# A graph network on one core: the sheaf's one-hot row in PSUM, four pairs to a transpose, and one flat form of the node products

### What does this kernel compute?

```python
xs, xd = x[src], x[dst]
def reflection(a, b):
    h = relu(concatenate([a, b], axis=1) @ W1.T + b1)      # 32 -> 64
    return h @ W2.T + b2                                    # 64 -> 16
F_s, F_d = householder(reflection(xs, xd)), householder(reflection(xd, xs))
L_sd = -einsum('eki,ekj->eij', F_s, F_d)
coef = deg_inv_sqrt[src] * deg_inv_sqrt[dst]
msg_s = coef[:, None] * einsum('eij,ej->ei', L_sd, xd)
msg_d = coef[:, None] * einsum('eji,ej->ei', L_sd, xs)
out = x - zeros_like(x).at[src].add(msg_s) - zeros_like(x).at[dst].add(msg_d)
```

### Which lines change?

In the sheaf, `DirectSums` is given a PSUM bank in which a copy of the index row and the one-hot rows lie, as it already was in the product layer. To make room, transposes and hidden layer share one two-bank tile and the vectors have a bank of their own. Four of a group's five pairs are transposed at once (128 columns in, 128 partitions out) and the fifth by itself; the hidden layer is five products, each with first weights that are zero outside the 32 rows of its pair, and the ScalarE copy moves 128 x 256 in place of 32 x 640. TensorE now transposes group q+1 ahead of the hidden layer of group q, and no longer waits for the copy of group q+1 ahead of the vectors of group q. `node_linear` and `packed_linear` become one flat function with a `pack` argument; the five products that were loops are flat with `pack` 1 and read their inputs without staging copies.

```diff
-def node_linear(k, name, src, w, out, K, M):
...
-            def _(v):
-                def stage_group(n, b, first=False):
-                    if not first:
-                        v.wait_ge(transposed, n - 1)
-                    v.tensor_copy(stage[b][:, :, :], src[:, cols(n, GRP), :]).then_inc(staged, 1)
...
-                with v.Fori(0, groups // 2 - 1) as j:
-                    stage_group(2 * j + 2, 0)
-                    evacuate(2 * j, 0)
-                    stage_group(2 * j + 3, 1)
-                    evacuate(2 * j + 1, 1)
-                evacuate(groups - 2, 0)
-                evacuate(groups - 1, 1)
...
-
-
-def packed_linear(k, name, src, w, out, K, M):
-
-    pack, most = P // K, 4
+def node_linear(k, name, src, w, out, K, M, pack):
+
+    most = 4
+    room = 512 // (512 // (pack * M))
     columns = [(at, min(pack, NT - at)) for at in range(0, NT, pack)]
     batches = [columns[n:n + most] for n in range(0, len(columns), most)]
     with ExitStack() as st:
         c = Ctx(k.nc, st)
+        if pack > 1:
+            whole = src.rearrange("p t f -> p (t f)")
...
-                    v.tensor_copy(out[:, first:first + count, :],
-                                  pO[n % 2][:, 0:count * M].rearrange("p (g m) -> p g m", m=M)).then_inc(evacuated, 1)
+                    if count % pack == 0:
+                        v.tensor_copy(out[:, first:first + count, :].rearrange("p (e g) m -> p e g m", g=pack),
+                                      pO[n % 2][:, 0:len(batch) * room].rearrange("p (e r) -> p e r", r=room)
+                                      [:, :, 0:pack * M].rearrange("p e (g m) -> p e g m", m=M)).then_inc(evacuated, 1)
+                    else:
+                        v.tensor_copy(out[:, first:first + count, :],
+                                      pO[n % 2][:, 0:count * M].rearrange("p (g m) -> p g m", m=M)).then_inc(evacuated, 1)
...
                     for e, (at, count) in enumerate(batches[n]):
                         mm = pe.transpose(pT[n % 2][0:count * K, e * P:(e + 1) * P],
-                                          src[:, at:at + count, :].rearrange("p g f -> p (g f)"), k.ident[:, :])
+                                          src[:, at, :] if count == 1 else whole[:, at * K:(at + count) * K],
+                                          k.ident[:, :])
                     mm.then_inc(transposed, 1)
...
                     for e, (at, count) in enumerate(batches[n]):
-                        mm = pe.matmul(pO[n % 2][:, e * pack * M:(e * pack + count) * M], tT[n % 2][0:count * K, e, :],
+                        mm = pe.matmul(pO[n % 2][:, e * room:e * room + count * M], tT[n % 2][0:count * K, e, :],
                                        wide[0:count * K, 0:count, :].rearrange("p g m -> p (g m)"),
                                        start=True, stop=True)
                     mm.then_inc(product, 1)
...
-        pairT = c.sb(name + "_pairT", [2 * D, 2, GRP * P // 2])
-        hid = c.sb(name + "_hid", [P, 2, GRP * P // 2])
-        both = c.ps(name + "_pTV", [P, 1024])
-        pT, pV = both[0:2 * D, 0:GRP * P], both[:, GRP * P:GRP * P + GRP * 2 * D]
-        pH = c.ps(name + "_pH", [P, 2, 512])
-        sums = DirectSums(c, name + "d", wide)
+        pairT = c.sb(name + "_pairT", [P, 2, P])
+        hid = c.sb(name + "_hid", [P, GRP * P])
+        mid = c.ps(name + "_pHT", [P, 1024])
+        pH, pT = mid[:, 0:GRP * P], mid[:, GRP * P:GRP * P + 2 * P]
+        pV = c.ps(name + "_pV", [P, GRP * 2 * D])
+        sums = DirectSums(c, name + "d", wide, c.ps(name + "_near", [P, 512])[:, :])
...
-        HALF = GRP * P // 2
+        STACK = P // (2 * D)
...
                     def transpose(n):
                         pe.wait_ge(paired, n + 1)
                         pe.nop(nofuse=True)
+                        pe.transpose(pT[:, 0:P], pair[:, 0:STACK, :, :].rearrange("p g n d -> p (g n d)"),
+                                     k.ident[:, :])
+                        pe.transpose(pT[0:2 * D, P:2 * P], pair[:, STACK, :, :].rearrange("p n d -> p (n d)"),
+                                     k.ident[:, :]).then_inc(transposed, 1)
+
+                    def hidden_layer(n):
                         for g in range(GRP):
-                            mm = pe.transpose(pT[:, g * P:(g + 1) * P],
-                                              pair[:, g, :, :].rearrange("p n d -> p (n d)"), k.ident[:, :])
-                        mm.then_inc(transposed, 1)
-
-                    def hidden_layer(n):
-                        pe.wait_ge(copied, n + 1)
-                        for h in range(2):
-                            mm = pe.matmul(pH[:, h, 0:HALF], w1[:, :], pairT[:, h, :], start=True, stop=True)
+                            mm = pe.matmul(pH[:, g * P:(g + 1) * P], w1[:, g % STACK, :], pairT[:, g // STACK, :],
+                                           start=True, stop=True)
                         mm.then_inc(hidden, 1)
 
                     def vectors(n):
                         pe.wait_ge(relued, n + 1)
-                        flat = hid[:, :, :].rearrange("p a q -> p (a q)")
                         for g in range(GRP):
-                            mm = pe.matmul(pV[:, g * 2 * D:(g + 1) * 2 * D], flat[:, g * P:(g + 1) * P], w2[:, :],
+                            mm = pe.matmul(pV[:, g * 2 * D:(g + 1) * 2 * D], hid[:, g * P:(g + 1) * P], w2[:, :],
                                            start=True, stop=True)
                         mm.then_inc(vectored, 1)
                     def group_step(q, d=None, half=0):
+                        pe.wait_ge(copied, i * NG + q + 1)
+                        transpose(i * NG + q + 1)
                         hidden_layer(i * NG + q)
-                        transpose(i * NG + q + 1)
                         if d is not None:
                             sums.tensor(pe, i - 1, d, half)
-                        pe.wait_ge(copied, i * NG + q + 2)
                         vectors(i * NG + q)
                     transpose(i * NG)
                     group_step(0)
@@ -1675,10 +1604,13 @@
                             group_step(2 * m + (1 + half), 2 * m + half if direct_before else None, half)
                     with pe.Fori(DC + 1, NG - 1) as q:
                         group_step(q)
+                    pe.wait_ge(copied, i * NG + NG)
                     hidden_layer(i * NG + (NG - 1))
                     pe.wait_ge(evacuated, i * NG + (NG - 1))
                     vectors(i * NG + (NG - 1))
                 sums.tensor_first(pe)
+                pe.matmul(pT[:, :], sums.oh_lo[0][:, :], wide[0][:, 0:2 * P // D, :].rearrange("p t d -> p (t d)"),
+                          start=True, stop=True)
                 chunk(0, False)
                 with pe.Fori(0, PAIRS) as j:
...
@@ -1691,12 +1623,12 @@
             def _(a):
                 def copy(n):
                     a.wait_ge(transposed, n + 1)
-                    a.activation(pairT[:, :, :].rearrange("p a q -> p (a q)"), pT[:, 0:GRP * P],
+                    a.activation(pairT[:, :, :].rearrange("p a q -> p (a q)"), pT[:, :],
                                  ACT.Copy).then_inc(copied, 1)
 
                 def relu(n):
                     a.wait_ge(hidden, n + 1)
-                    a.activation(hid[:, :, :], pH[:, :, 0:HALF], ACT.Relu, bias=b1[:, 0:1]).then_inc(relued, 1)
+                    a.activation(hid[:, :], pH[:, :], ACT.Relu, bias=b1[:, 0:1]).then_inc(relued, 1)
 
                 def chunk(i, b, j):
                     copy(i * NG)
...
             with ExitStack() as s4:
                 gat_normalise(k, "g1n", agg, k.x, pself, H1, D, Ctx(nc, s4))
-            node_linear(k, "g1b", agg[:, :, 0:H1 * D], w1d[:, :], h1, H1 * D, H1 * C1)
+            node_linear(k, "g1b", agg[:, :, 0:H1 * D], w1d[:, :], h1, H1 * D, H1 * C1, 1)
             with ExitStack() as s4:
                 tmp = Ctx(nc, s4).sb("g1_tmp", [P, NT, H1 * C1])
                 selu(k, "g1s", h1, tmp, b1[:, :])
-            node_linear(k, "g1c2", h1, w2[:, :], h2, H1 * C1, C2 + 2)
+            node_linear(k, "g1c2", h1, w2[:, :], h2, H1 * C1, C2 + 2, 1)
 
 
...
+            node_linear(k, "g2f", agg[:, :, 0:C2], wf[:, :], y, C2, D, 1)
 
         def residual(v, ch):
...
@@ -2325,19 +2257,24 @@
     tab = k.dram("tab5", [NP, D + 1])
     with ExitStack() as st:
         c = Ctx(nc, st)
-        w1 = c.sb("s_w1", [2 * D, 2, HID])
+        STACK = P // (2 * D)
+        w1 = c.sb("s_w1", [P, STACK, 2, HID])
         b1 = c.sb("s_b1", [2 * HID, 1])
         w2 = c.sb("s_w2", [2 * HID, 2, D])
         b2 = c.sb("s_b2", [P, 2 * D])
         xd = c.sb("s_xd", [P, NT, D + 1])
         direct = c.sb("s_direct", [P, NT, D])
         agg = c.sb("s_agg", [P, NT, D])
-        vector_block(k, "sz", lambda v, ch: ch(v.memset(w2[:, :, :], 0.0)))
+
+        def clear(v, ch):
+            ch(v.memset(w2[:, :, :], 0.0))
+            ch(v.memset(w1[:, :, :, :], 0.0))
+        vector_block(k, "sz", clear)
```

(53 more changed lines are left out.)

### What did one profiled run look like?

The page is one execution under the profiler, slowest core; times in us unless marked ns, Lnnn a source line. Parts: engine busy times, 40 slices in busy tenths (PEclk is TensorE's granted clock), DMA queues, the critical chain, the costliest instruction groups (busy, mean ns, idle before and its releaser), DMA issues. The chain is left out here.

```text
span 41936.7 us, 262604 instructions
## 1 busy us (share of the span) xinstructions
PE 15099.1 (36%) x70057; PEld 11032.3 (26%) x70057; DVE 16010.6 (38%) x34392; ACT 2525.6 (6%) x3815; POOL 20266.5 (48%) x20275
## 2 busy tenths in 40 slices
PE   1111101111110455544455551344334343357774
PEld 0111101000010344433444441222222222135553
DVE  2333354332235444444444441233323232434444
ACT  0000000000000000000000000001000000023331
POOL 5555522555552443343443335546654656456553
PEclk5555555555555666666666665666666666667776
DMA  2000022110103000000000001000000000100001
GB/s 44 13 13 13 13 66 62 21 21 19 21 21 106 21 19 21 20 20 18 19 21 21 21 18 11 9 8 12 12 9 11 10 11 10 48 15 14 14 14 47
DMA packets 1118836, 945.85 MB, mean 23 GB/s; under 512 B 610300, under 2 KB 1061524, under 8 KB 1093524
## 3 DMA queue, kind: packets, MB, share of 16 engines
q1 hardware_dynamic: 469732, 706.32, 5.6%
q0 software_dynamic: 646368, 201.76, 4.2%
q10 hardware_dynamic: 1872, 28.29, 0.2%
HBM read 506.74 MB, written 428.17 MB: 22 GB/s over the span
## 5 line engine op out<-in xcount | busy, mean ns | idle before, releaser
L1224 POOL DMA_INDIRECT messages<-se_M,se_rstage x2625 | 2993.3, 1140 | 3663.4 <-DVE se_M L1613 2676.6
L558 POOL DMA_INDIRECT g2g_G<-tab,g2g_stage x3125 | 2954.9, 946 | 2556.3 <-DMA maxes<-g2g_S 1292.7
L558 POOL DMA_INDIRECT g1g_G<-tab,g1g_stage x3125 | 2954.6, 945 | 2396.1 <-issue 1569.9
L558 POOL DMA_INDIRECT c1c_G<-tab,c1c_stage x2125 | 2220.5, 1045 | 3337.7 <-DMA scan<-c1c_G 2552.3
L558 POOL DMA_INDIRECT c2c_G<-tab16b,c2c_stage x2125 | 2213.7, 1042 | 3169.3 <-DMA scan<-c2c_G 2425.3
L558 POOL DMA_INDIRECT se_G<-tab,se_stage x3125 | 3013.9, 964 | 1086.2 <-issue 1071.9
L1224 POOL DMA_INDIRECT messages<-pe_M,pe_rstage x2625 | 2638.3, 1005 | 1793.0 <-ACT pe_M L1931 1015.9
L1558 DVE TENSOR_TENSOR se_V<-se_pTV,s_b 128x160 f32 (+1 forms) x625 | 202.8, 324 | 6378.4 <-remote 4325.9
L1119 DVE SCALAR_TENSOR_TENSOR g2gh_junk<-g2gh_pB,g2gh_src_f,earlier 128x128 f32<-128x128 f32 (+4 forms) x2625 | 1459.1, 614 | 2756.0 <-remote 1897.5
L805 PE MATMUL g1gh_acc<-g1gh_oh_hi,g1gh_oh_lo 128*128 128x100 bf16 x6250 | 778.1, 272 | 4523.1 <-issue 3578.2
L1350 PE MATMUL c1cm_acc<-c1cm_hot,c1cm_part 128*128 128x512 f32 x6500 | 1929.5, 446 | 1103.2 <-issue 761.9
(11 more groups left out here) (611 smaller groups left out, 34197.8 us busy)
## 6 DMA issues: line engine op xcount, KB each, us to landing
scans<-g1w_W SPq DMA_DIRECT2D x25, 3187.5 KB, 9.9
c1cm_row<-match SPq DMA_DIRECT2D x500, 128.0 KB
c2cm_row<-match SPq DMA_DIRECT2D x500, 128.0 KB
edges<-g2g_G SPq DMA_DIRECT2D x25, 2062.5 KB
g2w_G<-edges SPq DMA_DIRECT2D x25, 2062.5 KB, 11.6
scans<-g2w_W SPq DMA_DIRECT2D x25, 2062.5 KB, 7.3
g1g_G<-tab,g1g_stage POOLq DMA_INDIRECT x3125
g2g_G<-tab,g2g_stage POOLq DMA_INDIRECT x3125
```

The costliest lines, as they stand in the source:

```text
L558: g.indirect_dma_start(out=G[b][:, t, :], out_offset=None, in_=table, in_offset=bass.IndirectOffsetOnAxis(ap=stage[b][:, t:t + 1], axis=0) ...
L1224: g.indirect_dma_start(out=view, in_=M[b][:, DC + t, :], in_offset=None, out_offset=bass.IndirectOffsetOnAxis(ap=stage[b][:, t:t + 1], axis=0)
```

### What were the times without the change?

| | |
|---|---|
| time, median of 3 runs | 42171.86 us (42145.09 to 42267.07) |
| the profiled execution | 41938.56 us, span 41936.7 us |
| PE busy | 15099.1 us (36%) |
| PE weight loads | 11032.3 us (26%) |
| VectorE (DVE) busy | 16010.6 us (38%) |
| ScalarE (ACT) busy | 2525.6 us (6%) |
| GpSimd (POOL) busy | 20266.5 us (48%) |
| mean granted TensorE clock | 0.614 |

### What did the forecast say?

In the sheaf's edge stage a loop through VectorE, TensorE and ScalarE, coupled to GpSimd, was taken to set the time. New order +570, scatters -300, node products -40 gave +230 us: 42400 us, range 41750 to 43050.

### Faster or slower?

Change in run time: +2.8%.

| | before | after |
|---|---|---|
| time, median of 8 runs | 42099.68 us (41910.68 to 42267.07) | 43291.76 us (43236.99 to 43342.61) |
| ratio to before | | 1.0285, 95% interval 1.0263 to 1.0308 |
| traced span | 41936.7 us | 43276.0 us |
| sheaf's edge stage, from the first gather to the last eviction | 10552 us | 11999 us |
| mean distance from one chunk's messages to the next | 419 us | 479 us |

The kernel became 2.85% slower. A ratio here is worked out from the fast runs of both kernels, with its interval, and is not the quotient of the two medians. The traced spans differ by 1339 us, and the sheaf's edge stage alone by 1447 us; the other stages together differ by about 100 us the other way, nearly all of it in the graph convolution's edge work ahead of the sheaf, whose code is the same in both kernels (5639 us before, 5536 after).

The account below looks back on a forecast made before the run.

Parts of the forecast that it names:

- the row in PSUM as a gain of 300 us: Sheaf's edge stage: 135 ns off each of 2625 scatter issues, 354 us of GpSimd's time, say 300 us off the kernel.
- the gap of the new order: Sheaf's quick steps: transposes ahead of the hidden layer leave VectorE's 1.55 us evict-and-pack time open; 7.1 us, 1.2 us more.
- the 512 steps of the sum: Sheaf group steps outside the 113 long waits, about six microseconds each; 1.2 us more on each makes 610 us.
- The new step as a whole: Sheaf's quick steps: 610 us lost, at most part hidden under GpSimd's stream; say 570 us.
- The forecast "slower": Whole kernel: slower given 0.52, same 0.15, faster 0.33; +230 us expected.
- The rival of the prediction: Sheaf's edge stage: freed GpSimd stream shortens slow stretches more than quick steps lose; 500 us off, about 41850 us; faster 0.33.
- The flat node products: Node products: as many transposes and multiplications as before, staging copies ran beside TensorE; 40 us off.

### Why was the prediction wrong?

The prediction said 42400 us, in a range of 41750 to 43050, slower being the likeliest; measured were 43291.76 us, 1192 us more than before in place of the 230 of its sum.

A few words are used below as follows. A group step is one pass of five edge columns through VectorE, TensorE and ScalarE; it is called quick when it takes under 12 us. The stream is GpSimd's row of indirect transfers (scatters, then gathers) beside the steps. A record is one entry of TensorE in the trace: a transpose has one, a float32 product two.

**Main cause.** Two parts of the change lose time in the sheaf's edge stage, which went from 10552 to 11999 us. The row in PSUM loses about 700 us: with the row put back into SBUF alone the stage took 11303 us (with the old order the two places of the row lay 1102 us apart). The new order of TensorE's work loses the rest and eats the gain of the four-at-once transposes: with the old order, the row in SBUF and a bank of its own for the transposes, everything else as after the change, the stage took 10093 us and the kernel 1.3 to 1.6% less than before.

**The step that failed: the row in PSUM as a gain of 300 us.** The prediction took 135 ns off each of 2625 scatter issues and held a shorter GpSimd stream for a gain on the path. The issues did get shorter (1140 to 1045 ns), but the sign of the term was wrong: it measured as a loss of 696 us in the stage, and GpSimd's wait for messages grew from 2676.6 to 4187.7 us. While GpSimd issues one indirect transfer after the other without a break, TensorE takes 2.8 us for each of its records, whatever their size: 30 records, 84 us a step, against 6.5 us when GpSimd is idle. Before, VectorE's wide one-hot product with both inputs in SBUF held up about one transfer in each step (1.85 us in place of 0.96), and in 7 of 23 chunks nearly all steps beside the scatters ran in 6 to 9 us; in the trace before, 157 steps in the stream were quick, after the change none. That the interruption does this, and not the memory of the row, is borne out by a second kernel without it: cutting that product to 16 columns in the kernel before, which leaves out most of its sums and adds no work, also left no quick step in the stream and made the kernel 3.1% slower (1.0311, 1.0247 to 1.0376).

The Trainium skill, page "SBUF — State Buffer", section "SBUF: two separate sides", states that VectorE and GpSimd share a port pair as an exclusive lock, which a VectorE instruction with two SBUF inputs holds against a GpSimd instruction that reads SBUF. The trace agrees: 1.85 us with both inputs in SBUF, 0.96 with the row in PSUM. The page makes of the lock a loss for GpSimd; here giving the lock up cost the kernel more than it gave GpSimd. The page also states that TensorE never waits on anyone at its SBUF ports. The runs do not show at which point TensorE's records wait, only that they take 2.8 us each beside the stream.

**Right in kind, wrong in size: the gap of the new order.** The prediction said that the transposes, put ahead of the hidden layer, leave open the gap in which VectorE evicts and packs, for 7.1 us a quick step instead of 5.9. The gap is there, but it measured 1.12 us and not 1.55, the hidden layer 1.1 us (to the start of the sums) and not 1.4, and the period 6.37 us and not 7.1. The median step without GpSimd was 6.50 us after and 5.84 before, so the new step, order and transposes together, costs 0.66 us and not 1.2; on the 512 steps of the sum that would be about 340 us (an estimate), not 610. With the old order and the four-at-once transposes it was 5.24 us: the order alone costs 1.26 us, and the transposes give half of it back. The new step as a whole was put at a loss of 570 us and measured 751 with the row in SBUF (11303 against 10552). That these are near each other is in part luck: about half of the 751 us is not the longer quick step, and comes with quick steps lost in the stream (93 left of 157) and with slow steps of 84 us in place of 75.6, neither of which was in the sum. The forecast "slower" rested on this term and had the right sign.

**Why the two add up.** In the kernel after, GpSimd's stream takes about 304 us of each chunk, and in it only four steps get done. The other 20 run after it, while GpSimd waits 182 us for the messages. Every one of them is 1.6 us longer than need be: on average they took 6.75 us, and 5.13 with the old order and the row in PSUM. That is 32 us a chunk, and indeed with the old order that wait was 150 us and the chunk 455 us instead of 486.

**The rival of the prediction** (the freed stream shortens the slow stretches, 41850 us) is out: no kernel with an uninterrupted stream had a single quick step in it.

**The flat node products** were to bring 40 us. The five together took 352 us in place of 344 (the largest difference 76.3 in place of 71.7 us): no gain. In the slowest of them TensorE was already busy for 71.0 of the 71.7 us before, so the staging copies that went had run beside it.

**What stays open.** Why TensorE takes 2.8 us a record is not settled. Nor is what tips a chunk of the kernel before into the quick or the slow kind: a second VectorE product with two SBUF inputs in each step split the hold-up over two transfers more than it lengthened it, and did not bring more quick chunks (ratio 1.0046, 0.9991 to 1.0101). The size of the row's loss is uncertain by some 150 us, as kernels with interruptions repeated their stage only to 57 and 153 us. The kernel before took 39185, 41390, 42100, 42179 and 42857 us in five measurements, partly because the other stages differ from one to the next, on one chip too (28.7 to 31.4 ms of the traced spans), so the ratio to it is a ratio to an unstable kernel; the kernel after repeated its edge stage on another chip to 5 us.

### What carries over to other kernels?

A stall on an engine off the critical path can be what keeps another engine quick: before taking it away, find a stretch of the trace in which it is already absent and read how the path runs there. Where waits end on "remote", divide the time until the consumer starts by the producer's records: a constant quotient over records of different sizes points to a rate of the engine, not to a signal that comes late. And before reordering a queue to make room in memory, look at what the old order had filled the gap with; a layout that keeps it (here the transposes in the vectors' bank, by which row and old order fitted together) may fit as well.

### What did the runs show of the hardware?

Beside an unbroken stream of indirect transfers on GpSimd (one in 1.26 us), TensorE took about 2.8 us for each float32 record in every trace of this study (steps of 75 to 76 us with 27 records, of 83 to 84 us with 30), with the one-hot row in either memory, while ScalarE's and VectorE's instructions ran at their usual durations (the ReLU 0.80 us, the eviction 0.32). With one stall of about 1 us in every three to seven transfers it could run at full pace, in part of the chunks. And a kernel in which that comes and goes is unstable: 5 or 7 short chunks in two traces of the kernel before, 153 us apart, where the kernels with no interruption repeated their stage to 5 and 20 us.
